# A fused attention and expert layer: router work in two-step items, gathers in two batches ahead of the output weights, first-layer weights in halves

**Profiler page.** How to read it: one execution, slowest core, us unless ns; L and a number is a source line. 1 busy time by engine, 2 the same in 40 slices (tenths; PEclk the granted TensorE clock), 3 DMA queues, 4 the chain that set the end, 5 groups by cost and what they waited for, 6 DMA issues and landing times.

```text
span 1559.1 us, 24753 instructions; the slowest of 8 cores (1542.3 to 1559.1 us)
## 1 busy us (share of the span) xinstructions
PE 1437.6 (92%) x9188; PEld 782.2 (50%) x9188; DVE 488.2 (31%) x673; ACT 604.0 (39%) x847; POOL 331.0 (21%) x302
## 2 busy tenths in 40 slices
PE   4978898897877699999999999999999999999995
PEld 2444444444444346546546546645645645645642
DVE  5556566667633210012140012141012141011042
ACT  3668888877665414203303303303302402402400
POOL 4112222312123131101053101044101034000033
PEclk9989999999888899999999999999999999999998
DMA  9821120106441999709599907689915689914268
GB/s 241 233 82 43 41 55 29 29 1 133 99 95 32 153 146 158 134 0 155 90 153 162 179 0 130 98 144 164 186 17 100 104 145 162 154 27 70 39 98 134
DMA packets 74904, 164.30 MB, mean 105 GB/s; under 512 B 4632, under 2 KB 37528, under 8 KB 74144
## 3 DMA queue, kind: packets, MB, share of 16 engines
q0 software_dynamic: 67904, 131.09, 51.7%
q1 hardware_dynamic: 6880, 31.56, 7.6%
HBM read 191.96 MB, written 54.54 MB: 158 GB/s over the span
## 4 chain that ended last, share of the span: by engine, by line
PE 83%; DMA 6%; DVE 4%; issue 3%; DVEq 2%; POOL 1%; ACT 0%; SPq 0%; POOLq 0%; ACTq 0%
PE SC L906 28%; PE SC L878 15%; PE PF L765 8%; PE PC L878 8%; PE PF L878 8%; PE PC L823 6%; PE SC L798 3%; PE SC L765 3%; DMA y<-xr 2%; PE SC L902 2%; DMA xstA<-xn_tm,idx_sb 1%; DVE nb L1238 1%; DVEq L1061 1%; PE SC L842 1%; DMA xt<-x 1%
## 5 line engine op out<-in xcount | busy, mean ns | idle before, releaser
L906 PE MATMUL SC<-w2b,h_sb 128*128 128x512 bf16 x2048 | 443.4, 379 | 0.0
L977 ACT ACTIVATE p<-SC,cneg 128x1024 bf16<-128x1024 f32 (+1 forms) x288 | 292.8, 1066 | 102.0 <-PE SC L798 99.5
L906 PEld LDWEIGHTS SC<-w2b,h_sb 128*128 128x128 bf16 x2048 | 199.6, 98 | 243.2 <-issue 3.3
L1022 ACT ACTIVATE h_sb<-SC,b_sb 128x364 bf16<-128x364 f32 (+1 forms) x192 | 107.9, 562 | 544.5 <-PE SC L878 544.5
L878 PE MATMUL SC<-xg,w1b 128*128 128x364 bf16 (+1 forms) x1536 | 252.6, 317 | 0.0
L823 PE MATMUL PC<-p,v_sb 128*128 128x256 bf16 (+1 forms) x1152 | 158.6, 275 | 43.3 <-DVE nb L1238 25.8
L878 PEld LDWEIGHTS SC<-xg,w1b 128*128 128x128 bf16 x1536 | 149.4, 98 | 85.7
L823 PEld LDWEIGHTS PC<-p,v_sb 128*128 128x128 bf16 x1152 | 102.1, 100 | 100.2 <-issue 83.2
L878 PE MATMUL PF<-xg,w1b 128*128 128x364 bf16 (+1 forms) x768 | 133.7, 317 | 0.0
L878 PE MATMUL PC<-xg,w1b 128*128 128x364 bf16 (+1 forms) x768 | 133.7, 317 | 0.0
L765 PE MATMUL PF<-xn_fm,wp 128*128 128x512 bf16 x464 | 121.6, 387 | 12.1 <-DVE q L1205 4.8
(11 more groups left out here) (167 smaller groups left out, 1092.3 us busy)
## 6 DMA issues: line engine op xcount, KB each, us to landing
w1b<-w POOLq DMA_DIRECT2D x32, 1024.0 KB, 10.9
w2b<-w POOLq DMA_DIRECT2D x32, 1024.0 KB, 20.7
xt<-x SPq DMA_DIRECT2D x16, 512.0 KB, 15.0
xl<-x SPq DMA_DIRECT2D x16, 512.0 KB, 3.6
y<-x SPq DMA_DIRECT2D x16, 512.0 KB, 9.4
y<-xr POOLq DMA_DIRECT2D x16, 512.0 KB, 13.6
wp<-wqk POOLq DMA_DIRECT2D x8, 512.0 KB, 7.0
xn_tm<-xnb POOLq DMA_DIRECT2D x16, 256.0 KB, 10.6
```

Source lines behind the costliest of these rows:

```text
L906: m = t.matmul(pt[:, half * 512:(half + 1) * 512], h_sb[:, hc * CAP + tt * 128:hc * CAP + (tt + 1) * 128], w, start=(hc == 0), stop=(hc == ...
L977: a.activation(p_of(i)[:].rearrange("p (h c) -> p h c", h=2)[:, :, 0:n], SC[i % 3][:].rearrange("p (h c) -> p h c", h=2)[:, :, 0:n], AF.Ex ...
L1022: a.activation(h_sb[:, hc * CAP + st.at[k]:hc * CAP + st.at[k] + st.chunks[k]], PH[i % 4][:, 0:st.chunks[k]], AF.Gelu, bias=b1_sb[:, col:c ...
```

**Timings so far.**

| what | value |
|---|---|
| the three runs | 1558.11, 1666.52 and 1809.89 us (median 1666.52) |
| the profiled execution's own time | 1560.66 us |
| its span, slowest core (core 3) | 1559.1 us |
| spans of the 8 cores | 1542.3 to 1559.1 us |
| TensorE busy | 1437.6 us, 92% of the span |
| ScalarE busy | 604.0 us, 39% |
| VectorE busy | 488.2 us, 31% |
| GpSimd busy | 331.0 us, 21% |
| end of the output projection, start of the expert layers | about 585 us |

**Computes.**

```python
xn = _layernorm(x, axis=-1)
x = x + _L0_attn_ref(xn, L0_attn_w_qkv, L0_attn_w_out) + _L0_ffn_ref(xn, ...)

# attention: B, S, E = x.shape; H, D = 16, 64
qkv = jnp.einsum('bse,fe->bsf', x, w_qkv)
scores = jnp.einsum('bhqd,bhkd->bhqk', q, k) * scale      # causal mask
attn = jax.nn.softmax(scores, axis=-1)
out = jnp.einsum('bhqk,bhkd->bhqd', attn, v)
return jnp.einsum('bse,fe->bsf', out, w_out)

# experts: E, K = 4, 2
logits = xf @ wr + br
topk_vals, topk_idx = jax.lax.top_k(logits, K)
gates = jax.nn.softmax(topk_vals, axis=-1)
h = jax.nn.gelu(jnp.einsum('nd,edh->enh', xf, w1) + b1[:, None, :], approximate=False)
y = jnp.einsum('enh,ehd->end', h, w2) + b2[:, None, :]
c = jnp.einsum('eh,ehd->ed', jax.nn.gelu(b1, approximate=False), w2) + b2
c_sum = c.sum(axis=0)
out = jnp.einsum('nk,nkd->nd', gates, y_sel - c_sel + c_sum[None, None, :])
```

**Patch.** The router's logits go two to every five steps, from step 6, instead of one to every three; its later items go one to every second step instead of one to every step. The first rows of an expert are gathered in two batches (tiles 0 to 3 and 4 to 8, in six buffers) instead of three batches of three (three buffers), the first of them ahead of the load of wo. Two pieces of w1 instead of four are loaded in the loop; the other two go between additions of projected rows, at row tiles 8 and 10. In a pair of steps the fillers are divided between two places (before the second values, and behind them), with up to two more where a block of queries begins. Only the output groups of the first four row tiles may be taken in the loop. The first eight steps take only fillers for v.

```diff
 ROUTE = ("logits", "max", "cmp", "mask", "gate", "gate2", "gate3")
-LATE = ("cum", "slot", "slot2", "high", "low", "scr", "B0", "B1", "B2", "B3", "B4",
+LATE = ("cum", "slot", "slot2", "high", "high2", "scr", "B0", "B1", "B2", "B3", "B4",
         "A0a", "A0b", "A1a", "A1b", "A2a", "A2b", "A3a", "A3b")
-N_LOG = 3 * len(LOG_PIECES) - 2
-STEP_LATE = N_LOG + 11
+
+LOG0 = 6
+
+
+def log_piece(i):
+    n, at = divmod(i - LOG0, 5)
+    return 2 * n + at // 2 if i >= LOG0 and at in (0, 2) and 2 * n + at // 2 < len(LOG_PIECES) else None
+
+
+N_LOG = LOG0 + 5 * len(LOG_PIECES) // 2 - 2
+STEP_LATE = N_LOG + 2 * len(ROUTE)
 NP = 6
-P_MOVE = (198, 252)
-I_GATHER = 234
+P_MOVE = (174, 252)
+
+I_GATHER = (230, 254)
+X_TILES = (range(0, 4), range(4, 9))
...
-                ready = [x for x in todo if free[x] <= now[0]]
-                if soon and not (ready and due[ready[0]] <= now[0] + 9):
+                ready = [x for x in todo if free[x] <= now[0] and (now[0] >= 8 or x[0] == "v")]
+                if soon and (soon[0][0] != "x" or not ready or due[ready[0]] > now[0] + 9):
...
-        if i == N_LOG + 6:
+        if i == N_LOG + 10:
             soon.append(("rank",))
             pops -= 1
-        if i >= STEP_LATE + len(LATE) and n_list < NE:
+        if i >= STEP_LATE + 2 * len(LATE) and n_list < NE:
...
-        for b in range(3):
-            if i == I_GATHER + 8 * b + 10:
-                soon += [("x", t, half) for t in range(3 * b, 3 * b + 3) for half in range(2)]
-                pops -= 24
+        for b in range(2):
+            if i == I_GATHER[b] + 10:
+                soon += [("x", t, half) for t in X_TILES[b] for half in range(2)]
+                pops -= 8 * len(X_TILES[b])
...
-            if k >= 7 * PER_PAIR and is_last(k) and STEPS[k][1] % 2 == 1:
+            if k >= 7 * PER_PAIR and is_last(k) and STEPS[k][1] == 1:
...
-        if i >= 2 and is_first(i - 2) and not is_last(i - 2):
-            n_a[j], _ = pull(want)
-        elif i >= 2 and is_last(i - 2) or soon and soon[0][0] == "x" and at[0] is None:
-            n_b[j], _ = pull(want)
+        if i >= 2 and is_first(i - 2):
+            n_a[j], _ = pull(min(2, want))
+        if soon and soon[0][0] == "x" and at[0] is None:
+            n_b[j], _ = pull(4)
+        else:
+            n_b[j], _ = pull(want - n_a[j] if i >= 2 and is_last(i - 2) else (want - n_a[j]) // 2)
...
-    xstA = [at(f"xstA{i}", [128, 1024], BF16, o_g + 2048 * i) for i in range(3)]
+    xstA = [at(f"xstA{i}", [128, 1024], BF16, o) for i, o in
+            enumerate([o_g, o_g + 2048, o_g + 4096, o_g + 6144, o_qk + 4096, o_qk + 6144])]
...
+    def x_place(t):
+
+        return t if t < 6 else t - 6
...
-            if i == I_GATHER:
+            if i == I_GATHER[0]:
                 g.wait_ge(s_idx, 1)
+            if i == I_GATHER[1]:
+
+                g.wait_ge(s_qk, 7 * PER_PAIR)
+                g.wait_ge(s_g, PLACE[("x", 3, 1)] + 1)
+            if i in I_GATHER:
+                for t in X_TILES[I_GATHER.index(i)]:
+                    pool_gather(g, t, xstA[x_place(t)], s_ga[t])
+                for t in X_TILES[I_GATHER.index(i)]:
+                    g.wait_ge(s_ga[t], 16)
+            if i == I_GATHER[0]:
                 g.dma_start(wo[:], wo_h.ap()).then_inc(s_wo, 16)
-            if i >= I_GATHER and (i - I_GATHER) % 8 == 0 and rows < 9:
-                if rows:
-                    g.wait_ge(s_g, PLACE[("x", rows - 1, 1)] + 1)
-                for t in range(rows, rows + 3):
-                    pool_gather(g, t, xstA[t % 3], s_ga[t % 3])
-                rows += 3
-                for k in range(3):
-                    g.wait_ge(s_ga[k], 16 * (rows // 3))
             if i == kq_done(7)[0]:
                 g.wait_ge(s_g, kq_done(7)[1] + 1)
-                for b in range(4):
+                for b in range(2):
...
+            if ts in (8, 10):
+                pool_w1(g, 0, ts // 2 - 2)
...
-                    t.wait_ge(s_ga[gr[1] % 3], 16 * (gr[1] // 3 + 1))
+                    t.wait_ge(s_ga[gr[1]], 16)
...
-                m = t.matmul(FB[b][:, dc * 128:(dc + 1) * 128], xstA[gr[1] % 3][:, ch * 128:(ch + 1) * 128],
+                m = t.matmul(FB[b][:, dc * 128:(dc + 1) * 128], xstA[x_place(gr[1])][:, ch * 128:(ch + 1) * 128],
...
-            if i == N_LOG + 2:
+            if i == N_LOG + 6:
...
-            v.drain()
+        if what == "high2":
             v.tensor_reduce(high[:], scr3, AX.X, ALU.add)
-        if what == "low":
+            v.drain()
             v.scalar_tensor_tensor(low[:], high[:], -128.0, posf[:], ALU.mult, ALU.add)
...
+            if gr == next(g for g in ORDER if g[0] in "kq" and g[1] == 1):
+
+                for b in range(4, 8):
+                    v.wait_ge(s_xs[b], 32)
...
-        if i % 3 == 0 and i // 3 < len(LOG_PIECES):
-            dve_logit(v, *LOG_PIECES[i // 3])
-        if N_LOG <= i < N_LOG + len(ROUTE):
-            dve_route(v, ROUTE[i - N_LOG])
-        if STEP_LATE <= i < STEP_LATE + len(LATE):
-            dve_route(v, LATE[i - STEP_LATE])
+        if log_piece(i) is not None:
+            dve_logit(v, *LOG_PIECES[log_piece(i)])
+        n = (i - N_LOG) // 2
+        if i >= N_LOG and i % 2 == 0 and n < len(ROUTE) + len(LATE):
+            dve_route(v, (ROUTE + LATE)[n])
...
-            if i == I_GATHER + 16:
+            if i == I_GATHER[1]:
```

More of the change, by code:

```diff
@@ L89, in tile_groups @@
     todo = sorted(due, key=lambda g: (due[g], g[0], g[2]))
-    total = 8 * len(todo) + 72
+    total = 8 * len(todo) + 64
     all_ = sum(step_cost(k) for k in range(N_ST))
@@ L393, in build_nc @@
     s_xy, s_y0 = sem("x_in_y"), [sem(f"y0_{b}") for b in range(4)]
-    s_ga, s_xz = [sem(f"gathA{t}") for t in range(3)], sem("xg_zeroed")
+    s_ga, s_xz = [sem(f"gathA{t}") for t in range(9)], sem("xg_zeroed")
     s_gb, s_tr, s_xe = [sem(f"gathB{t}") for t in range(NB)], sem("rows_transposed"), sem("rows_evicted")
@@ L658, in pool_prog @@
             g.dma_start(xn_h.ap()[ts * 128:(ts + 1) * 128, :], xnb[ts % 8][:]).then_inc(s_xs[ts % 8], 16)
-        rows = 0
         for i in range(N_ST):
@@ L1141, in dve_route @@
                             bass.AP(thr16, 0, [[16, 128], [0, 64], [1, 16]]), ALU.is_ge)
+        if what == "high2":
+            v.tensor_reduce(high[:], scr3, AX.X, ALU.add)
             v.drain()
-            v.tensor_reduce(high[:], scr3, AX.X, ALU.add)
-        if what == "low":
             v.scalar_tensor_tensor(low[:], high[:], -128.0, posf[:], ALU.mult, ALU.add)
```

**Outcome.** The kernel now needs 0.85% more time.

The changed kernel took 1572.5 us in the median of six executions against 1558.2 us. In those compared it took 1568.4 to 1575.0 us against 1556.6 to 1558.3, a ratio of 1.0085 (95% interval 1.0072 to 1.0099): slower by 0.85%, where 28 us less had been forecast. In each of these four executions one pair of neighbouring cores, not always the same, had a mean granted clock of 0.965 to 0.970, the other cores 0.983 to 0.991; in the profiled one the pair spent part of the loop at 0.81 of the clock. Measured again later, with no core at that clock in the executions compared, the same kernel took 1564.0 us against 1561.6 us, a ratio of 1.0014 (1.0005 to 1.0024).

A forecast was written before the change was run, and what follows sets the result against it. TensorE in the attention loop was taken to bound what the change can give; 5 + 8 + 7 + 11 = 31 us, less about 3, gave 28 off 1559: 1531 us, 8 times in 10 between 1510 and 1556.

The forecast's parts named there:

- fillers in two places: Attention loop: fillers before both value steps, with router items every second step, save 11 us of the two largest waits.
- The bubble at the loop's end: 530 to 543 us: VectorE waits to copy a ninth output group; 8 of about 10 us credited, less some 3.
- the long waits around the transposes: Two waits of TensorE in the loop, 7.3 and 4.8 us, should mostly go, worth 8 us.
- the clock: 460 to 480 us, TensorE at 0.67: full clock gives 4 us, and fillers in the gaps 3 more.
- waits behind VectorE: Attention loop: a third of the remaining 33 us of TensorE's two largest waits saved, 11 us.
- The wait for the accumulator's copy: TensorE's waits of 25.8 us in the attention loop, said to come when VectorE is busy with something longer.
- the single bank: The fillers' one bank in the attention loop: new waits on it cost about 3 us.
- the strongest way to a slower end: Output projection: two late w1 pieces hold additions, 17 us of stall; about 1571 us if the loop gains only 5.
- the halves: Two w1 pieces sent ahead in the loop instead of four, and two between later additions, whose held buffers cost some 3 us.

**Why the prediction was wrong.**

**The measured outcome.** The change consists of a gain of about 25 us and two losses of about 17 and 12.5 us that it need not have had. With the fillers in one place again the loop ends at 511.3 us instead of 536.2 before the change; that is the worth of the rest of the change. Of these 25 us some 16 are time in which TensorE no longer stands still between its first scores and its last values (77.2 us before, 61.4 then; means over the eight cores), and some 10 are less busy time, with one output group less in the loop and a mean granted clock of 0.98 instead of 0.95. With the fillers in two places the loop ends at 528.3 us. The two w1 pieces between the additions lengthen the stretch behind the loop from 100.5 to 113.0 us, on every core. The sum is +5 us on the mean core at the start of the first expert's second layer, and the slowest core, which sets the time, came out at +2.4 us (1564.0 against 1561.6). With both losses taken out, the w1 pieces behind the additions and the fillers in one place, the kernel took 1538.3 us, a ratio of 0.9862.

**Right: what binds.** TensorE in the loop sets the end and the expert layers do not change: from the first expert's second layer to the end the slowest core takes 915 us before and after. The bubble at the loop's end, where a ninth output group blocked VectorE (2.93 us of work in 13), is gone, and so are the long waits around the transposes. For these two and the clock the prediction credited 20 us, and 11 more for waits behind VectorE. The rest of the change gave 25 without the two filler places; which of its parts gave how much was not measured. The clock was sized too small: 4 us, from one stretch, while in the whole loop TensorE spent 46 us per core at the lower level of 1.2 GHz before and 17 with the fillers in one place.

**Wrong: fillers in two places, credited with part of 11 us saved.** They cost 17 us. The wait for the accumulator's copy did fall, from 25.8 to 14.7 us, but it falls as well with the fillers in one place (13.8 us on that kernel's slowest core), and two places alone in the kernel before left it at 24.0, so it is not the second place that saves it. What the second place adds is a wait at the bank: all fillers of the loop share one PSUM bank, and the next group can't start before VectorE has copied the last. With two places a group often ends ahead of the second values matmuls and the next starts right behind them. Counted in the program, 48 of the loop's 102 group boundaries have only the values matmuls of one step between them, against 17 with one place. A copy takes 0.69 us and stands in VectorE's queue behind other work, so TensorE waited 35.4 us for k, q and v with two places and 25.0 with one (slowest cores, late w1 pieces moved in both kernels). The traces of the changed kernel with two places and with one agree over all eight cores: TensorE stands still in the loop for 75.4 and for 61.4 us at the same mean clock of 0.98, which is 14 of the 17 us, and the waits of fillers for a copy are 46.3 and 29.4 us in all, 36.3 and 7.8 of them where only values matmuls lie between a group and the one before. The prediction had the single bank in its sum, at 3 us of "new waits".

**Wrong: the w1 pieces between the additions, priced at 3 us.** They cost 12.5 us. The mechanism stood in the prediction as the strongest way to a slower end, at 17 us, and was then set low in the sum. An addition is issued every 3.5 us and a buffer comes round after four of them, 13.8 us. The addition straight ahead of the first piece landed after 6.8 us, the one straight behind it after 17.2, and the last one behind both after 22.63, so the copies into these buffers stood still, and TensorE with them. Moved behind the last addition that any copy waits for, the same two pieces cost nothing: 1552.7 to 1557.0 us, and 100.6 us behind the loop, with the DMA engines as busy as before. Even all four in the loop cost nothing there, because the changed loop issues them 30 us ahead of the first addition instead of 6.5. So, with the rest of the change in place, the halves had no wait left to mend; which other part removed it (eight output groups in the loop, or an earlier end of the last projections) was not measured.

**Not foreseen: a clock of 0.81.** In the execution first profiled two cores ended the loop at 540.5 and 542.5 us, the other six at 526.1 to 534.8. These two ran about 160 us at 0.81. In the four executions behind the first ratio (1.0085) the slowest of the six cores outside the pair was 3 to 14 us below the slowest core, and measured later the same kernel took 1564.0 us with none of it. So it is part of the first ratio, and this kernel does not bring it by itself. What sets it off stays open.

**What to carry to other kernels.**

Before matmuls that fill gaps are divided finer, count how much lies between the end of one group and the start of the next in the same PSUM bank, and compare that with the copy that must come between them and its place in the copying engine's queue. A bulk load belongs in a DMA queue where no later transfer gates a buffer soon to be reused: well ahead of the first such transfer, or behind the last. And a change of several parts that comes out even is to be taken apart, since here a gain of 25 us lay under two losses.

**What the runs showed of the hardware.**

GpSimd's queue of transfers showed that a transfer waits for those issued ahead of it and not for those behind: an addition landed after 34.87 us behind four w1 pieces, after 22.63 us behind two, and after 7.8 us straight ahead of six pieces. The Trainium skill, "DMA: Bandwidth & Descriptors", section "Two DMAs through the same engine are not ordered", states that descriptors within one queue of one DMA engine start in order but are pipelined; these landings agree with the order of the start.

On cores 0 and 1 of the first profile the granted clock was neither of the two levels, 1.2 and 2.4 GHz, but 0.81 of the full clock from about 174 to 333 us of the span, while cores 2 and 3 of the same die stayed at 0.97 to 1.00 through 200 to 300 us. Core 1, in the columns of the stretches above:

```profile
170.00:180.00 10.00, 9.37 (x74) 5.01 (x73) 3.90 (x8) 6.73 (x7) 0.00 (x0) 0.88 0.43 97
180.00:330.00 150.00, 135.73 (x942) 68.94 (x941) 92.99 (x145) 113.69 (x126) 35.64 (x24) 0.81 0.12 28
330.00:340.00 10.00, 9.90 (x79) 5.28 (x78) 5.47 (x12) 9.20 (x12) 1.66 (x2) 0.95 0.79 175
700.00:1540.00 840.00, 840.00 (x4934) 462.57 (x4932) 166.03 (x148) 189.61 (x336) 168.86 (x135) 1.00 0.71 112
```

TensorE was less busy at 0.81 than later, where the same core kept it busy without a gap for 840 us at the full clock.

The Trainium skill, "TensorE: Matmul & The Clock Gate", section "Seeing it yourself", tells of a peak-current limiter that takes a whole die to 13/16 of the clock (81.2%) when three of its cores run dense matmuls, and holds it while the load lasts. The level agrees with the 0.81. In this execution the extent does not, for two cores of the die were held and two were not, and it did not come back under the denser load of the expert layers, where all eight cores ran at 1.00 from 700 to 1540 us.
